# A GRU input share moved from a TensorE preload to a ScalarE copy, and the next block's input share cut into 24 pieces

## What was changed

The share of n is now stored with three columns per state column (bias, zero, input), and ScalarE copies it into PSUM right after each step's tanh; the products add to it, and no matmul with the identity is left. The input share of the next block is cut from 6 parts of 128 columns into 24 pieces of 64 columns, one to three a step over steps 22 to 30, in three PSUM banks instead of two. The 8 transposes of the quantized FFN values go in halves, with a ScalarE copy of half the size after each. The transposes of the residual move from step 1 to steps 3 and 4 and into another bank, layer 0's down projection goes over three steps instead of four, the output matmul over six instead of three, and layer 1's weight chunks move into earlier steps.

```diff
-        gin = sb("gin", [P, 2, STEPS, GC, 2], F32)
+        gin = sb("gin", [P, 2, STEPS, GC, 3], F32)
...
-        gi_bank = [ps_gi, psA_bank[1]]
-        GI_PE, GI_ACT = 23, 24
+        gi_bank = [ps_gi, psA_bank[1], psA_bank[0]]
+        GI_PE = {22: (0, 1), 23: (1, 3), 24: (3, 6), 25: (6, 9), 26: (9, 12), 27: (12, 15), 28: (15, 18), 29: (18, 21),
+                 30: (21, 24)}
+        GI_ACT = {25: 0, 26: 1, 27: 2, 28: 3, 29: 4, 31: 5}
...
-        W1_STEP = [7, 8, 9, 10, 11, 12, 13, 14, 21, 27, 28, 29]
+        W1_STEP = [7, 8, 9, 10, 11, 12, 13, 14, 15, 16, 19, 20]
...
+            def n_share(par, u):
+                nc.scalar.copy(ps_n[:, 0:3 * GC], gin[:, par, u].rearrange("p g e -> p (g e)")).then_inc(ncopy_ok, 1)
+
             def act_block(blk, par, ffn0, ffn1):
                 for u in range(STEPS):
                     act_step(blk * STEPS + u, par, u)
+                    if u < STEPS - 1:
+                        n_share(par, u + 1)
                     if ffn0:
                         act_ffn0(u, blk + 1)
                         act_gi(u, blk + 1, 1 - par)
+                        if u == STEPS - 1:
+                            act.wait_ge(gi_ok, blk * 6 + 12)
+                            if not ffn1:
+                                act.wait_ge(ginit, 6)
+                            n_share(1 - par, 0)
...
             def pe_gi(u, nblk, npar):
 
-                if 0 <= u - GI_PE < 6:
-                    m = u - GI_PE
-                    if m == 0:
-                        pe.wait_ge(x1_ok, nblk + 1)
-                    if m >= 2:
-                        pe.wait_ge(gi_ok, nblk * 6 + (m - 1))
-                    for c in range(KC):
-                        mm = nc.tensor.matmul(gi_bank[m % 2][:, P * (m // 2):P * (m // 2 + 1)], wih[:, c, m * P:(m + 1) * P],
-                                              x1buf[:, npar, c, :],
+                if u in GI_PE:
+                    for q in range(*GI_PE[u]):
+                        m, half, c = q // 4, q // 2 % 2, q % 2
+                        if q == 0:
+                            pe.wait_ge(x1_ok, nblk + 1)
...
+                        if m >= 3 and not half and not c:
+                            pe.wait_ge(gi_ok, nblk * 6 + (m - 2))
+                        at = P * (m // 3) + 64 * half
+                        mm = nc.tensor.matmul(gi_bank[m % 3][:, at:at + 64], wih[:, c, m * P:(m + 1) * P],
+                                              x1buf[:, npar, c, 64 * half:64 * half + 64],
                                               start=(c == 0), stop=(c == KC - 1))
-                    mm.then_inc(gi_ps, 1)
+                        if half and c:
+                            mm.then_inc(gi_ps, 1)
...
-                if u == 23:
-                    pe.wait_ge(vq_ok, blk * 2 + 2)
-                    for c in range(IC):
+                if u in (22, 23):
+                    half = u - 22
+                    pe.wait_ge(vq_ok, blk * 2 + (half + 1))
+                    if half:
+                        pe.wait_ge(vqT_ok, blk * 2 + 1)
+                    for c in range(4 * half, 4 * half + 4):
                         mm = nc.tensor.transpose(psB_bank[0][:, 64 * c:64 * c + 64].bitcast(BF16), vq[:, c * P:(c + 1) * P], identb[:, :])
                     mm.then_inc(vqT_ps, 1)
-                if u in (29, 30, 31):
...
+                if u in Y_PE:
...
-                if u == 1:
-
-                    for c in range(KC):
-                        mm = nc.tensor.transpose(psA_bank[1][:, c * P:(c + 1) * P], x1buf[:, dpar, c, :], ident[:, :])
-                    mm.then_inc(x1k_ps, 1)
+                if u in (3, 4):
+                    c = u - 3
+                    if not c:
+                        wait(pe, res_ok, blk)
+                    mm = nc.tensor.transpose(psB_bank[1][:, c * P:(c + 1) * P], x1buf[:, dpar, c, :], ident[:, :])
+                    if c:
+                        mm.then_inc(x1k_ps, 1)
...
                 product(0, wlo, 0, hp, at)
                 product(0, whi, 0, hp, at)
+                pe.wait_ge(ncopy_ok, t + 1)
                 product(2, wlo, 0, hp, at)
...
-                    if u < STEPS - 1:
-                        pe.wait_ge(npre_ok, t + 1)
-                        preload_n(par, u + 1)
-                    elif ffn0:
-                        pe.wait_ge(gi_ok, blk * 6 + 12)
-                        if not ffn1:
-                            pe.wait_ge(ginit, 4)
-                        pe.wait_ge(npre_ok, t + 1)
-                        preload_n(1 - par, 0)
```

More of the change, by code:

```diff
@@ L238, in adaln_ffn_d2 @@
             sem(n) for n in ("kl_ok", "va_ok", "cout_ok", "cm_ok", "hblk_ok", "mrs_ok", "ms16_ok"))
-        grow_ok, zpad_ok = sem("grow_ok"), sem("zpad_ok")
+        grow_ok, zpad_ok, ncopy_ok = sem("grow_ok"), sem("zpad_ok"), sem("ncopy_ok")
         wnd_ok = sem("wnd_ok")
@@ L375, in n_bias @@
                 pool.wait_ge(biasS_ok, 2)
+                nc.gpsimd.memset(gin[:, par, :, :, 1], 0.0).then_inc(ginit, 1)
                 for c in range(KC):
@@ L401, in ffn0_dequant @@
                 if not half:
-                    wait(pool, iqT_ps, tile)
+                    wait(pool, iqT_ps, tile * 2)
                 nc.gpsimd.tensor_tensor(blocks(iq[:, sl]), blocks(yc[:, sl]), over_blocks(ms16[:, bl]),
@@ L544, in act_gi @@
             def act_gi(u, nblk, npar):
-                if 0 <= u - GI_ACT < 6:
-                    m = u - GI_ACT
+                if u in GI_ACT:
+                    m = GI_ACT[u]
                     gate, c = m // KC, m % KC
@@ L557, in act_gi @@
                     else:
-                        dst = gin[:, npar, :, B * c:B * c + B, 1].rearrange("p u b -> p b u")
-                    nc.scalar.activation(dst, gi_bank[m % 2][:, P * (m // 2):P * (m // 2 + 1)].rearrange("p (b u) -> p b u", b=B),
+                        dst = gin[:, npar, :, B * c:B * c + B, 2].rearrange("p u b -> p b u")
+                    nc.scalar.activation(dst, gi_bank[m % 3][:, P * (m // 3):P * (m // 3 + 1)].rearrange("p (b u) -> p b u", b=B),
                                          ACT.Identity, bias=biasS[:, m:m + 1], scale=gs[:, 0:1]).then_inc(gi_ok, 1)
@@ L569, in act_ffn0 @@
                     nc.scalar.activation(sig0[:, :], psA_bank[0], ACT.Sigmoid).then_inc(sig0_ok, 1)
-                if u == 18:
-                    act.wait_ge(iqT_ps, tile + 1)
-                    nc.scalar.copy(flat(iqT[:, :, :]), psB_bank[0].bitcast(BF16)).then_inc(iqT_ok, 1)
+                if u in (17, 18):
+                    half = u - 17
+                    act.wait_ge(iqT_ps, tile * 2 + (half + 1))
+                    nc.scalar.copy(flat(iqT[:, 4 * half:4 * half + 4, :]),
+                                   psB_bank[0][:, 256 * half:256 * half + 256].bitcast(BF16)).then_inc(iqT_ok, 1)
             def act_ffn(u, blk):
@@ L600, in act_ffn @@
                                          ACT.Identity, bias=magic[:, :], scale=c_vrnd[:, :]).then_inc(vrnd_ok, 1)
-                if u == 23:
-                    act.wait_ge(vqT_ps, blk + 1)
-                    nc.scalar.copy(flat(vqT[:, :, :]), psB_bank[0].bitcast(BF16)).then_inc(vqT_ok, 1)
-                if u == 1:
+                if u in (22, 23):
+                    half = u - 22
+                    act.wait_ge(vqT_ps, blk * 2 + (half + 1))
+                    nc.scalar.copy(flat(vqT[:, 4 * half:4 * half + 4, :]),
+                                   psB_bank[0][:, 256 * half:256 * half + 256].bitcast(BF16)).then_inc(vqT_ok, 1)
+                if u == 8:
                     wait(act, res_ok, blk)
                     act.wait_ge(x1k_ps, blk + 1)
-                    nc.scalar.copy(x1k[:, :], psA_bank[1][:, 0:H]).then_inc(x1k_ok, 1)
+                    nc.scalar.copy(x1k[:, :], psB_bank[1][:, 0:H]).then_inc(x1k_ok, 1)
             def act_w1(u):
@@ L650, in _ @@
             act.reg_load(neg_s, gs[0:1, 2:3].bitcast(I32))
+            act.wait_ge(ginit, 3)
+            act.wait_ge(gi_ok, 6)
+            act.wait_ge(acc_ok, 3)
+            n_share(0, 0)
             act_block(0, 0, True, False)
@@ L719, in _ @@
             F0_PE = dict(zip((0, 2, 3, 4, 5, 6, 7, 8), [(h, up, c) for h in range(2) for up in range(2) for c in range(KC)]))
+            Y_PE = {26: (0, 1), 27: (1, 2), 28: (2, 3), 29: (3, 4), 30: (4, 5), 31: (5, 8)}
             F1_PE = dict(zip(range(9, 17), [(h, up, c) for h in range(2) for up in range(2) for c in range(KC)]))
@@ L740, in pe_ffn0 @@
                             pe.wait_ge(inter_ok if up else gs0_ok, tile * 4 + 2)
[L741 to L744, removed]
+                        elif not up:
                             pe.wait_ge(selblk_ok, tile + 1)
@@ L751, in pe_ffn0 @@
                     half = u - 17
-                    if not half:
-                        pe.wait_ge(iq_ok, tile * 2 + 2)
+                    pe.wait_ge(iq_ok, tile * 2 + (half + 1))
+                    if half:
+                        pe.wait_ge(iqT_ok, tile * 2 + 1)
```

(78 more changed lines are left out.)

## The computation

```python
def cell(h, x):
    gi = x @ W_ih + b_ih
    gh = h @ W_hh + b_hh
    i_r, i_z, i_n = jnp.split(gi, 3, axis=-1)
    h_r, h_z, h_n = jnp.split(gh, 3, axis=-1)
    r = jax.nn.sigmoid(i_r + h_r)
    z = jax.nn.sigmoid(i_z + h_z)
    n = jnp.tanh(i_n + r * h_n)
    h_new = (1.0 - z) * n + z * h
    return (h_new, h_new)
...
x = x + _L0_ffn_ref(_L0_cond_ref(fside, cond[:, None, :], x, 2560), w_gate0, w_up0, w_down0)
x = x + _L1_ffn_ref(_L1_cond_ref(cond, x, W_ih, W_hh, b_ih, b_hh), w_gate1, w_up1, w_down1, ln_weight)
```

## The kernel as it stood

| what | value |
|---|---|
| median of 3 runs | 687.46 us (687.37 to 687.64) |
| profiled execution, its own time | 687.84 us |
| its span | 686.0 us |
| busy: TensorE, VectorE, ScalarE, GpSimd | 75%, 69%, 44%, 14% |
| mean granted TensorE clock | 0.523 of full speed |
| chain that ended last, by engine | TensorE 56%, VectorE 27%, ScalarE 10% |
| of it: L863 (products), L844 (preload), L781 (input share) | 26%, 11%, 7% |

### One profiled run, no edit

How to read it: one execution, slowest core, us unless ns; L and a number is a source line. 1 busy time by engine, 2 the same in 40 slices (tenths; PEclk the granted TensorE clock), 3 DMA queues, 4 the chain that set the end, 5 groups by cost and what they waited for, 6 DMA issues and landing times.

```text
span 686.0 us, 24458 instructions
## 1 busy us (share of the span) xinstructions
PE 512.8 (75%) x10059; PEld 477.1 (70%) x10124; DVE 474.6 (69%) x2039; ACT 304.9 (44%) x1317; POOL 98.4 (14%) x239
## 2 busy tenths in 40 slices
PE   2001666636989978997999799789979987998872
PEld 2000444415979878986998699789969987988851
DVE  5999999985774687378547846873785478456642
ACT  4179666553543434443534344344434434433422
POOL 2230000022020023003100400220041014000102
PEclk9555555556555555555555555555555555555555
DMA  9113000000000000000000000000000000000000
GB/s 319 81 61 123 1 1 3 1 0 1 3 2 3 3 3 2 3 11 3 3 10 3 2 3 10 3 3 3 11 2 2 11 3 3 2 11 3 3 10 8
DMA packets 8327, 12.58 MB, mean 18 GB/s; under 512 B 764, under 2 KB 6936, under 8 KB 8216
## 3 DMA queue, kind: packets, MB, share of 16 engines
q1 hardware_dynamic: 8072, 10.50, 4.4%
q10 hardware_dynamic: 144, 0.52, 0.4%
HBM read 9.98 MB, written 1.05 MB: 16 GB/s over the span
## 4 chain that ended last, share of the span: by engine, by line
PE 56%; DVE 27%; ACT 10%; issue 5%; POOL 1%; DMA 1%; SPq 0%; DVEq 0%; POOLq 0%; ACTq 0%
PE pk L863 26%; PE pk L844 11%; DVE hit L1023 5%; PE psA L781 4%; DVE bigS L1273 4%; PE pk L781 3%; ACT rrow L620 2%; DVE npre L1266 2%; PE psB L766 2%; PE psB L820 2%; ACT w_d L497 2%; ACT wq L497 2%; DVE sg L1037 2%; DVE hpart L1276 2%; DVE hpart L1271 2%
## 5 line engine op out<-in xcount | busy, mean ns | idle before, releaser
L863 PE MATMUL pk<-hpart,whi 128*128 128x4 f16 (+1 forms) x5120 | 228.4, 167 | 22.3 <-DVE hpart L1276 22.2
L863 PEld LDWEIGHTS pk<-hpart,whi 128*128 128x128 f16 x5120 | 195.8, 103 | 24.7 <-DVE hpart L1276 24.5
L863 PE MATMUL pk<-hpart,wlo 128*128 128x4 f16 x3072 | 184.5, 168 | 9.9 <-DVE hpart L1271 9.4
L863 PEld LDWEIGHTS pk<-hpart,wlo 128*128 128x128 f16 x3072 | 153.3, 108 | 15.0 <-DVE hpart L1271 11.8
L844 PEld LDWEIGHTS pk<-gin,ident 128*128 128x128 f32 x512 | 133.7, 322 | 22.2 <-DVE npre L1266 4.5
L844 PE MATMUL pk<-gin,ident 128*128 128x16 f32 x512 | 126.0, 326 | 17.8 <-DVE npre L1266 15.8
L1266 DVE TENSOR_TENSOR_SCAN npre<-rrow,pk 128x24 f32<-128x24 f32 x256 | 52.1, 204 | 124.9 <-ACT rrow L620 124.3
L620 ACT ACTIVATE rrow<-pk 128x8 f32<-128x8 f32 x256 | 46.7, 182 | 200.0 <-PE pk L863 199.4
L1271 DVE TENSOR_TENSOR_SCAN hpart<-zrow,bigS 128x24 f16<-128x24 f32 x256 | 58.6, 229 | 42.1 <-ACT bigS L624 40.3
L671 PE MATMUL psA<-onesb,hit 128*128 128x1 bf16 x512 | 33.7, 170 | 58.1 <-DVE hit L1023 54.6
L622 ACT ACTIVATE zrow<-pk 128x8 f32<-128x8 f32 x256 | 46.6, 182 | 60.3 <-PE pk L863 59.1
(11 more groups left out here) (222 smaller groups left out, 772.4 us busy)
## 6 DMA issues: line engine op xcount, KB each, us to landing
w_g<-in_L_ffn_w_gate_dram SPq DMA_DIRECT2D x2, 1024.0 KB, 5.8
w_u<-in_L_ffn_w_up_dram SPq DMA_DIRECT2D x2, 1024.0 KB, 6.9
w_d<-in_L_ffn_w_down_dram SPq DMA_DIRECT2D x2, 1024.0 KB, 7.5
xs<-in_x_dram SPq DMA_DIRECT2D x4, 256.0 KB, 6.4
out_dram<-res SPq DMA_DIRECT2D x32, 32.0 KB, 1.6
whh<-in_L_cond_W_hh_dram SPq DMA_DIRECT2D x1, 768.0 KB, 9.7
wih<-in_L_cond_W_ih_dram SPq DMA_DIRECT2D x1, 768.0 KB, 10.9
cond_bc<-in_cond_dram ACTq DMA_DIRECT2D x1, 512.0 KB, 5.2
```

What stands on the lines that cost most here:

```text
L863: mm = nc.tensor.matmul(o, lhsT, rhs, start=False, stop=(last is not None and k == KC - 1), skip_group_check=True)
```

## On the chip

Change in run time: +2.1%.

The changed kernel takes 702.34 us (median of 4, 701.84 to 703.26) against 687.55 us beside it: ratio 1.0212, 95% interval 1.0193 to 1.023. It is slower by about 15 us, where 669 us were forecast. The profiled execution has a span of 699.4 us against 686.0 us.

The account below looks back on a forecast made before the run. TensorE's queue and the recurrence's own latency were taken to share the bound. Gains of 3 us a block for seven blocks, about 1 us in the last and 0.7 us behind it, less 2 to 4 us at the start: 669 us, range 658 to 686.

Parts of the forecast that it names:

- an fp32 record is floored near 0.12 us: On TensorE, two 16-column preload records cost 0.24 us, so one fp32 record costs at least about 0.12 us.
- 0.27 to 0.29 us for a 64-column piece: In the input share, a 64-column piece of two records takes this, against 0.53 us for 128 columns.
- The sum of the last ten steps of a block: With shorter input-share steps at 1.95 us, a block's last ten steps fall from about 20.4 to 18.3 us.
- the forecast had 1.95 us: One input-share step: three pieces, the recurrent products and one output matmul of about 0.22 us give 1.95 us.
- The forecast's own rival on the slow side: 64-column record costs as a 128-column one: nine steps about 2.3 us each, start loses 5 us; slower overall 0.10.
- Its total of 691 us: Kernel time forecast if a 64-column record costs as much as a 128-column one: about 691 us.
- The start: Opening input share, run without products, has twice as many pieces and a mask transpose inside: 2 to 4 us lost.
- The ScalarE copy is hidden: ScalarE's copy of n's share after tanh, about 0.2 us, stays off the path except at a block's last step.
- The 0.3 us at a block's last step: There ScalarE's copy queues behind the last input share, about 0.3 us.
- Moving the residual transposes and dropping the preload in the steps 0 to 21: Transposes leave step 1 and the preload beside other transposes goes: about 1.3 us more gained a block.
- The last block: The change gains about 1 us in the last block.
- the tail: Behind the last block, the change gains 0.7 us.

## Review

### Why the prediction was wrong

**The main cause: cutting the input share's fp32 matmuls from 128 to 64 columns doubled the records and left each as long as it was.** The changed kernel with 12 whole matmuls a block put back, and all else of the change kept, took 672.1 us, 30.2 us less than the changed kernel; the kernel before with nothing but this cut took 729.5 us, 41.5 us more than before. TensorE's fp32 records with new weights followed each other every 0.213 us with 32 columns (16 records in 3.41 us), and groups of records grew by the same 0.21 us a record with 64 and with 128.

**The step that failed: "an fp32 record is floored near 0.12 us", from the 0.24 us that two preload records show in the chain, and from it 0.27 to 0.29 us for a 64-column piece.** A piece is two records and cost 0.43 us, the price that a whole 128-column matmul already had. The 0.24 us was read as a price, but it was a remainder. The groups of input-share records in the chains shown fit one form: 0.213 us a record, and behind the last one about 0.21 us if it has 128 columns, 0.11 us with 64, 0.05 us with 32. So 4 records of 128 make 1.06 us, 6 of 64 make 1.38 us, 6 of 32 make 1.33 us, 8 of 64 make 1.81 us. By this form the preload's two records took 0.43 us of TensorE in the kernel before, but 0.19 us of that fell under the end of the 128-column group ahead, and the chain puts only the rest, 0.24 us, down to the preload. Where TensorE had been idle before it, the same chain of the kernel before has the preload at 0.45 us:

```profile
418.47 0.20 issue
418.67 0.45 PE pk L844 x2
```

Dividing the sum of a whole part and the preload behind it, 1.06 + 0.24 us, by its six records would have given 0.217 us.

The Trainium skill, "TensorE: Matmul & The Clock Gate", section "Back-to-back issue gap", has it that in a stream of weight loads and matmuls both set the spacing. The trace fits that, with 0.213 us a record at 32, 64 and 128 columns: at 32 and 64, something other than the columns sets the spacing. The Trainium skill, on the same page, section "Weight-path perf modes — Fast Weight Load (FWL) and DoubleRow", says that the fast weight load is not used for FP32. The trace fits that too: 32 products with fp16 weights of the same 128 x 128 take 0.83 us, 0.026 us each, an eighth. That the weight load is what the 0.213 us consist of is the likeliest reading; no run here changed the weights' type alone, so it is argued and not shown.

**The sum of the last ten steps of a block: 18.3 us forecast, 22.6 us measured, 20.5 us before.** Five of the nine steps with pieces, those with six records and an output matmul (26 to 30), took 2.43 us each, where the forecast had 1.95 us; the other four took 1.87 to 2.25 us. The forecast's own rival on the slow side, that a 64-column record costs as much as a 128-column one, had the mechanism right, and its price as well: it had about 2.3 us for each of the nine steps, and they took 2.29 us on average. Its total of 691 us was too low for its own terms. With them a block loses 0.9 us (2.2 us more in the last ten steps, 1.3 us less elsewhere), seven blocks 6.3 us and the start 5 us, and 1.7 us come back in the last block and behind it: about 697 us. The start then took 6.5 us and the gains elsewhere were smaller. In the forecast itself 2.1 and 1.3 us a block make 3.4 us, of which it carried about 3 us; this rounding is small beside the miss.

**The start: 2 to 4 us lost were forecast, 6.5 us measured.** With the matmuls whole again the first scan began at 171.3 us instead of 176.2 us, before at 169.7 us; 4.9 us of the loss hang on the cut. The kernel before with nothing but the cut also began its first scan at 176.2 us, so there the cut alone made the full 6.5 us. The 24 additional records make 24 x 0.213 = 5.1 us. A second thing lies in it: before, the opening share ran at the higher clock level, 2.4 GHz (granted clock 1.00 from 166.0 to 167.8 us, groups of four 128-column records 0.55 us apart at 165.89 and 166.44 us, 0.14 us a record), after the change at the lower, 1.2 GHz (granted clock 0.50), with 0.213 us a record. How much of the 6.5 us each made isn't separated.

**What was right.** The ScalarE copy is hidden: in 256 copies TensorE's weight load waited 1.6 us on it, and the kernel before with this copy alone took 675.3 us, 12.6 us less. The 0.3 us at a block's last step, where the copy stands behind ScalarE's move of the last input share, came as forecast (1.99 us instead of 1.68 us). Moving the residual transposes and dropping the preload in the steps 0 to 21 gave 0.7 us a block, not 1.3 us: step 1 fell by 0.40 us, step 5 by 0.21 us and step 18 by 0.16 us, all three to 1.63 us. Ordinary steps stayed at 1.63 us, so there the preload was hidden wholly. The forecast names no further steps for the missing 0.6 us. The last block gave 1.2 us (1 forecast), the tail 0.2 us (0.7 forecast).

**The balance, by runs:** copy alone -12.6 us; the remaining moves of the change, with whole matmuls, -3.2 us (672.1 against 675.3 us); the cut +30.2 us; together +14.4 us of the 14.8 us measured.

### What to carry to other kernels

Price an instruction by the spacing of several of its kind in a row, never by what the chain of waits leaves to a short group behind a long one: the long one's tail hides part of the short one. Before a matmul is cut along its moving columns to fit it into gaps, look whether its records already stand as close as narrower ones do: here fp32 records of 16 to 128 columns, each with weights of its own, all cost 0.21 us at the lower clock level, so a cut by columns only multiplies them. Cutting along the stored parts (whole matmuls, one or two a step) spread the same work at no price that shows: the last ten steps of a block took 19.02 us, and 19.25 us with ScalarE's copy and the matmuls left in their six steps. In two of the steps the next limit was then ScalarE's move of the share into PSUM.

### What the runs showed of the hardware that was not expected

The granted clock of a trace can stand at 1.00 while TensorE works at the pace of the lower level, 1.2 GHz. In the kernel before with the cut alone, the row of the stretch 167 to 172 us (columns: stretch, busy us by engine, granted clock, DMA share, GB/s) says 1.00, as all of that execution does; the changed kernel's row for 165 to 174 us says 0.50:

```profile
167.00:172.00 5.00, 5.00 (x26) 5.00 (x25) 0.00 (x0) 1.29 (x3) 0.00 (x0) 1.00 0.00 0
```

```profile
165.00:174.00 9.00, 9.00 (x44) 9.00 (x43) 0.00 (x0) 2.38 (x5) 0.00 (x0) 0.50 0.00 0
```

Yet the records of 64 columns have the same pace in both (cut alone first, then the changed kernel; timeline of TensorE):

```profile
167.09 1.91 PE L783 MATMUL pk<-x1buf,wih 128*128 128x64 f32 x8
168.79 1.91 PE L783 MATMUL psA<-x1buf,wih 128*128 128x64 f32 x8
```

```profile
168.92 1.91 PE L808 MATMUL pk<-x1buf,wih 128*128 128x64 f32 x8
...
170.62 3.62 PE L808 MATMUL psA<-x1buf,wih 128*128 128x64 f32 x16
```

Eight records take 1.70 us from one group's start to the next in both, 0.213 us a record; where the higher level did act, in the opening of the kernel before, it was 0.14 us. Steps 0 to 21 of the two kernels that share the old schedule also agree, 41.97 us, with one row at 0.50 and the other at 1.00. What a stretch ran at is therefore read from the spacing of known instructions, and the granted clock stands beside it. The Trainium skill, "TensorE: Matmul & The Clock Gate", section "Seeing it yourself", says that the clock's trace events have been seen to be unreliable. This case agrees, 1.00 beside 0.213 us a record.
